# x tiles 0 to 7 in a place of their own, weight casts spread over the attention steps, and first feed-forward products inside the last ones

## The edit

Tiles 0 to 7 of x get buffers of their own (`xs`, in the later place of `fcA`), and the bias load moves behind the first x tiles. The casts wait for all eight of these tiles to be normalised, and then go one at each attention step, in smaller pieces and with rows of 1024 or 2048 elements. W_fc is split by columns instead of by rows, so that `fcA` alone serves feed-forward products 0 to 15. Fifteen of these products of the first group run in steps 28 to 32, in the same three `pD` banks, and from step 29 the scores of a step are issued ahead of the output projection of the step before. The second weights are loaded in four pieces. ScalarE copies the first four turned x tiles in place of VectorE.

```diff
+FILL = {28: 2, 29: 4, 30: 3, 31: 3, 32: 3}
+EARLY = range(29, NA)
...
+        now += [("fc", 0, fc + k) for k in range(FILL.get(i, 0))]
...
+    last = [("fc", 0, fc)] + [("o", NT - 1, nh) for nh in range(2)]
+    rest = [("fc", 0, n) for n in range(fc + 1, 32)] + [("fc", s, n) for s in range(1, NS) for n in range(32)]
...
+    sb("xs", [128, 8 * C], F32, 66560)
...
+    PIECES = (range(18, 27), range(16, 18), range(0, 16), range(27, 32))
...
+    def x_tile(t):
+        return A["xs"][:, C * t: C * t + C] if t < 8 else A["xt"][:, C * ((t - 8) % 3): C * ((t - 8) % 3) + C]
...
         for i in range(NA):
-            scores(i)
             for g in BEFORE[i]:
                 dense(g)
             turn_weights(i)
+            if i + 1 in EARLY:
+                scores(i + 1)
             for g in AFTER[i]:
                 dense(g)
             if i + 8 < NT:
                 turn_xn_tile(i + 8)
             attend(i)
+            if i + 1 < NA and i + 1 not in EARLY:
+                scores(i + 1)
...
-        for t in range(3):
+        for t in range(4):
             load_x(t)
-        E.dma_start(A["bo"][:], bout_d).then_inc(d_c, 16)
-        for t in range(NT):
+        for t in range(1, NT):
+            if t == 5:
+                E.dma_start(A["bo"][:], bout_d).then_inc(d_bo, 16)
             if t + 3 < NT:
                 E.wait_ge(v_xn, t + 1)
                 load_x(t + 3)
...
-        for kc in range(4):
-            E.dma_start(A["fcA"][:, FF * kc: FF * (kc + 1)], wfcT_d[128 * kc: 128 * (kc + 1), :]).then_inc(d_fa, 16)
...
-        for b in range(8):
-            E.dma_start(wpr_sc[512 * b: 512 * (b + 1), :],
-                        wprojT_d[512 * b: 512 * (b + 1), :]).then_inc(d_cast, 16)
...
+        def step_begins(i):
+            E.wait_ge(p_d, done_with(BEFORE[i][0]))
...
+        E.wait_ge(v_xn, 8)
+        for b in range(4):
+            step_begins(b)
+            E.dma_start(fcA[:, 2 * b: 2 * b + 2, :], fc_src[:, 2 * b: 2 * b + 2, 0: FF // 2]).then_inc(d_fa, 16)
+
+        for b in range(8):
+            step_begins(4 + b)
+            k0, c0 = 2 * (b // 2), 1024 * (b % 2)
+            E.dma_start(fc_sc[:, k0: k0 + 2, c0: c0 + 1024],
+                        fc_src[:, k0: k0 + 2, FF // 2 + c0: FF // 2 + c0 + 1024]).then_inc(d_cf, 16)
+        for b in range(16):
+            step_begins(12 + b)
+            E.dma_start(pr_sc[:, 2 * b: 2 * b + 2, :], pr_src[:, 2 * b: 2 * b + 2, :]).then_inc(d_cp, 16)
```

More of the change, by code:

```diff
@@ L77, in dup_width @@
     return 128 - 16 * s
+FILL = {28: 2, 29: 4, 30: 3, 31: 3, 32: 3}
+EARLY = range(29, NA)
 def dense_order():
     first = [("qk", 0, h) for h in range(16)] + [("v", i, nh) for i in range(4) for nh in range(2)]
-    before, after = [], []
+    before, after, fc = [], [], 0
     for i in range(NA):
@@ L89, in dense_order @@
             now += [("qk", s + 1, 4 * j + h) for h in range(4)]
+        now += [("fc", 0, fc + k) for k in range(FILL.get(i, 0))]
+        fc += FILL.get(i, 0)
         before.append(now)
         after.append([("o", i - 2, nh) for nh in range(2)] if i >= 2 else [])
[L92 to L97, removed]
+    last = [("fc", 0, fc)] + [("o", NT - 1, nh) for nh in range(2)]
+    rest = [("fc", 0, n) for n in range(fc + 1, 32)] + [("fc", s, n) for s in range(1, NS) for n in range(32)]
+    return first, before, after, last, rest
+FIRST, BEFORE, AFTER, LAST, REST = dense_order()
+DENSE = FIRST + [g for i in range(NA) for g in BEFORE[i] + AFTER[i]] + LAST + REST
 DENSE_AT = {g: n for n, g in enumerate(DENSE)}
@@ L104 @@
     COUNT.append((_e, _done[_e]))
-ACT_DENSE, DVE_DENSE = _done["act"], _done["dve"]
 def done_with(g):
@@ L138, in build_program @@
     st_sc = nc.dram_tensor("st_sc", [L, C], BF16, kind="Internal").ap()
-    wfc_sc = nc.dram_tensor("wfc_sc", [C // 2, FF], BF16, kind="Internal").ap()
+    wfc_sc = nc.dram_tensor("wfc_sc", [C, FF // 2], BF16, kind="Internal").ap()
     wpr_sc = nc.dram_tensor("wpr_sc", [FF, C], BF16, kind="Internal").ap()
@@ L182, in build_program @@
     sb("fcB", [128, 4 * FF], BF16, 1024)
-    sb("prA", [128, 16 * C], BF16, 33792)
+    sb("hsb", [128, 32 * 512], BF16, 33792)
     sb("xnc", [128, 2 * 4096], BF16, 99328)
-    sb("hsb", [128, 32 * 512], BF16, 115712)
+    sb("prA", [128, 16 * C], BF16, 115712)
     sb("prB", [128, 16 * C], BF16, 148480)
@@ L208, in sem @@
         return stack.enter_context(nc.semaphore("s_" + name))
-    d_c, d_wo, d_xs, d_fa, d_fb, d_cast = (sem("d_" + n) for n in ("c", "wo", "xs", "fa", "fb", "cast"))
+    d_c, d_bo, d_wo, d_xs, d_fa, d_fb, d_cf, d_cp = (
+        sem("d_" + n) for n in ("c", "bo", "wo", "xs", "fa", "fb", "cf", "cp"))
+    d_x0 = [sem("d_x0%d" % n) for n in range(8)]
     d_w = [sem("d_w%d" % n) for n in range(6)]
@@ L214, in build_program @@
     d_st = [sem("d_st%d" % n) for n in range(2)]
-    d_p = [sem("d_p%d" % n) for n in range(3)]
+    d_p = [sem("d_p%d" % n) for n in range(4)]
     d_xn = [sem("d_xn%d" % n) for n in range(2)]
@@ L219, in build_program, with x_landed @@
     d_o = [sem("d_o%d" % n) for n in range(3)]
-    p_d, p_s, p_t, p_o, p_h, p_y = (sem("p_" + n) for n in ("d", "s", "t", "o", "h", "y"))
-    a_d, a_e, a_ln, a_rs, a_pt, a_ot, a_rl, a_g = (
-        sem("a_" + n) for n in ("d", "e", "ln", "rs", "pt", "ot", "rl", "g"))
+    p_d, p_s, p_t, p_o, p_y = (sem("p_" + n) for n in ("d", "s", "t", "o", "y"))
+    a_d, a_e, a_ln, a_rs, a_pt, a_ot, a_g = (
+        sem("a_" + n) for n in ("d", "e", "ln", "rs", "pt", "ot", "g"))
     v_me, v_d, v_va, v_xn, v_xt, v_sm, v_cd, v_pw, v_dup, v_h, v_ac, v_ot = (
         sem("v_" + n) for n in ("me", "d", "va", "xn", "xt", "sm", "cd", "pw", "dup", "h", "ac", "ot"))
-    FC_FIRST = list(range(0, 8)) + list(range(16, 32)) + list(range(8, 16))
+    PIECES = (range(18, 27), range(16, 18), range(0, 16), range(27, 32))
+    FC_FIRST = [fc for piece in PIECES for fc in piece]
     def fc_order(s):
         return FC_FIRST if s == 0 else list(range(32))
+    def x_tile(t):
+        return A["xs"][:, C * t: C * t + C] if t < 8 else A["xt"][:, C * ((t - 8) % 3): C * ((t - 8) % 3) + C]
+    def x_landed(t):
+        return (d_x0[t], 16) if t < 8 else (d_x[(t - 8) % 3], 16 * ((t - 8) // 3 + 1))
     def tensor_engine(E):
@@ L262, in dense @@
                                   start=(kc == 0), stop=(kc == 7))
+                elif kind == "fc":
+                    if kc == 0 and part == 0:
+                        E.wait_ge(d_xn[w % 2], 16 * (w // 2 + 1))
+                    if kc == 0 and w == 0 and part in (0, 16):
+                        E.wait_ge(d_fa if part == 0 else d_fb, 64)
+                    w0 = 2048 * kc + 128 * (part % 16)
+                    x0 = 4096 * (w % 2) + 512 * kc
+                    mm = E.matmul(bank[:], A["fcA" if part < 16 else "fcB"][:, w0: w0 + 128],
+                                  A["xnc"][:, x0: x0 + 512], start=(kc == 0), stop=(kc == 7))
                 else:
@@ L321, in attend @@
             mm.then_inc(p_o, 1)
-        E.wait_ge(d_c, 48)
+        E.wait_ge(d_c, 32)
         for t in range(4):
@@ L327, in tensor_engine @@
             dense(g)
-            if n in (3, 7, 11, 15):
-                turn_xn_tile(4 + n // 4)
+            if n in (4, 7, 10, 13):
+                turn_xn_tile(4 + (n - 4) // 3)
+        scores(0)
         for i in range(NA):
-            scores(i)
             for g in BEFORE[i]:
@@ L339, in tensor_engine @@
             attend(i)
+            if i + 1 < NA and i + 1 not in EARLY:
+                scores(i + 1)
         for g in LAST:
             dense(g)
-        E.wait_ge(v_d, DVE_DENSE)
         for s in range(NS):
[L346 to L360, removed]
+            for g in REST:
+                if g[1] == s:
+                    dense(g)
             for tt in range(4):
@@ L368, in tensor_engine @@
                             E.wait_ge(v_h, 32 * s + (fc + 1 if s > 0 else max(fc_order(0)[:k + 1]) + 1))
-                        if m == 0 and fc in (0, 16, 8):
-                            E.wait_ge(d_p[{0: 0, 16: 1, 8: 2}[fc]], 16)
+                        if m == 0:
+                            for n, piece in enumerate(PIECES):
+                                if fc == piece[0]:
+                                    E.wait_ge(d_p[n], 16)
                         h0 = 512 * fc + 128 * tt
@@ L386, in evacuate @@
                 dst = (qr if part < 8 else kr)[:, part % 8, 512 * (w % 2): 512 * (w % 2) + 512]
+            elif kind == "fc":
+                if 32 * w + part >= 4:
+                    E.wait_ge(v_h, 32 * w + part - 3)
+                dst = A["hrl"][:, 512 * (part % 4): 512 * (part % 4) + 512]
             else:
@@ L391, in evacuate @@
                 dst = A["vr"][:, c0: c0 + 512]
-            E.activation(dst, pD[n % 3][:], AF.Copy).then_inc(a_d, 1)
+            E.activation(dst, pD[n % 3][:], AF.Relu if kind == "fc" else AF.Copy).then_inc(a_d, 1)
         def rstd(t):
@@ L399, in rstd, with take_xn @@
```

(127 more changed lines are left out.)

## The program it belongs to

```python
xn = layernorm(x)                               # x: 8 x 4096 x 1024, f32
qkv = xn @ w_qkv                                # 1024 x 3072; 8 heads of 128
win = qkv[:, starts[:, None] + arange(4)]       # windows of 4 rows, step 2
attn = softmax(q @ k^T * C**-0.5)               # 4 x 4 in each window and head
y = (attn @ v) @ w_out + b_out
s = scatter_add of y onto the rows of its window
h = square(relu(xn @ W_fc^T))                   # 4096 wide
m = h @ W_proj^T
g = silu(mean of 5 leaky integrate-and-fire spikes driven by m)
out = x + s * g
```

## Baseline

| | |
|---|---|
| time, median | 1613.58 us |
| span of the profiled execution | 1614.1 us (slowest of 8 cores, 1608.7 to 1614.1 us) |
| TensorE matmul busy | 1424.0 us (88%), 7274 matmuls |
| VectorE, ScalarE busy | 649.9 us (40%), 389.4 us (24%) |
| mean granted TensorE clock | 0.954 on the slowest core |
| DMA | 123.57 MB, 77 GB/s over the span |
| an x tile, issue to landing | 3.8 us (median of 32) |
| a cast of W_proj to scratch, issue to landing | 182.6 us (median of 8) |

### Profiler output for the unedited kernel

How to read it: one execution, slowest core, us unless ns; L and a number is a source line. 1 busy time by engine, 2 the same in 40 slices (tenths; PEclk the granted TensorE clock), 3 DMA queues, 4 the chain that set the end, 5 groups by cost and what they waited for, 6 DMA issues and landing times.

```text
span 1614.1 us, 20382 instructions; the slowest of 8 cores (1608.7 to 1614.1 us)
## 1 busy us (share of the span) xinstructions
PE 1424.0 (88%) x7274; PEld 674.7 (42%) x7274; DVE 649.9 (40%) x1172; ACT 389.4 (24%) x654; POOL 19.6 (1%) x34
## 2 busy tenths in 40 slices
PE   1991019999999999669999999999999999999997
PEld 0440005555545554334444444444444444444443
DVE  2330005454545442332452542633624525426335
ACT  0330003333333333213113022031131230220310
POOL 3000000000000000000000000000000000000000
PEclk9996559999999999789999999999999999999998
DMA  9999972122122020534130220210311302201102
GB/s 186 202 173 111 112 105 72 53 73 79 47 79 72 15 98 14 176 92 131 29 119 10 71 86 1 92 65 1 124 34 49 109 1 86 72 1 66 66 1 92
DMA packets 44144, 123.57 MB, mean 77 GB/s; under 512 B 3472, under 2 KB 17936, under 8 KB 41616
## 3 DMA queue, kind: packets, MB, share of 16 engines
q1 hardware_dynamic: 32944, 84.54, 15.7%
q0 software_dynamic: 11104, 37.75, 15.0%
HBM read 113.89 MB, written 46.14 MB: 99 GB/s over the span
## 4 chain that ended last, share of the span: by engine, by line
PE 87%; another core or an unknown queue 7%; DVE 3%; DMA 2%; issue 1%; ACT 1%; SPq 0%; DVEq 0%; ACTq 0%
PE pD L358 27%; PE pO L373 14%; PE pS L373 14%; PE pD L252 14%; PE pD L270 8%; PE pD L261 7%; PE pT L308 1%; DMA xt<-x 1%; PE pS L297 1%; PE pS L294 1%; DMA bo<-b_out 1%; PE pO L319 1%; PE pT L282 1%; DVE cc L517 0%
## 5 line engine op out<-in xcount | busy, mean ns | idle before, releaser
L252 PE MATMUL pD<-xnT,wq 128*128 128x512 bf16 x1024 | 230.7, 384 | 113.7 <-ACT kr L392 106.7
L358 PE MATMUL pD<-xnc,fcA 128*128 128x512 bf16 x1024 | 262.8, 379 | 1.2 <-DVE stt L566 1.2
L358 PE MATMUL pD<-xnc,fcB 128*128 128x512 bf16 x1024 | 262.8, 379 | 0.0
L462 ACT ACTIVATE hrl<-pD 128x512 bf16<-128x512 f32 x256 | 152.8, 597 | 353.2 <-PE pD L358 346.7
L598 DVE TENSOR_TENSOR hsb<-hrl 128x512 bf16<-128x512 bf16 x256 | 107.8, 424 | 303.4 <-ACT hrl L462 294.7
L252 PEld LDWEIGHTS pD<-xnT,wq 128*128 128x128 bf16 x1024 | 100.8, 99 | 237.1 <-issue 119.9
L358 PEld LDWEIGHTS pD<-xnc,fcA 128*128 128x128 bf16 x1024 | 100.1, 98 | 122.3 <-issue 1.7
L358 PEld LDWEIGHTS pD<-xnc,fcB 128*128 128x128 bf16 x1024 | 100.2, 98 | 120.8
L270 PE MATMUL pD<-wo,oT 128*128 128x512 bf16 x512 | 126.3, 404 | 1.3 <-ACT oT L423 1.3
L566 DVE SCALAR_TENSOR_TENSOR stt<-bo,pD 128x512 bf16<-128x512 f32 x60 | 41.3, 688 | 196.2 <-PE pD L270 196.2
L261 PE MATMUL pD<-wq,xnT 128*128 128x512 bf16 x528 | 118.8, 379 | 0.1
(11 more groups left out here) (58 smaller groups left out, 888.9 us busy)
## 6 DMA issues: line engine op xcount, KB each, us to landing
xt<-x SPq DMA_DIRECT2D x32, 512.0 KB, 3.8
xi<-x SPq DMA_DIRECT2D x32, 512.0 KB, 4.8
out<-xi SPq DMA_DIRECT2D x32, 512.0 KB, 3.0
wpr_sc<-w_projT POOLq DMA_DIRECT2D x8, 1024.0 KB, 182.6
xn_sc<-xnT SPq DMA_DIRECT2D x8, 1024.0 KB, 5.0
st_sc<-stt SPq DMA_DIRECT2D x32, 256.0 KB, 2.1
xnc<-xn_sc SPq DMA_DIRECT2D x8, 1024.0 KB, 8.2
sti<-st_sc SPq DMA_DIRECT2D x32, 256.0 KB, 4.8
```

The source lines that it names most:

```text
L252: mm = E.matmul(bank[:], A["wq"][:, base: base + 128], xnT[:, kc, c0: c0 + 512], start=(kc == 0), stop=(kc == 7))
L358: mm = E.matmul(pD[n % 3][:], A["fcA" if kc < 4 else "fcB"][:, w0: w0 + 128], A["xnc"][:, x0: x0 + 512], start=(kc == 0), stop=(kc == 7))
L462: E.activation(A["hrl"][:, h0: h0 + 512], pD[n % 3][:], AF.Relu).then_inc(a_rl, 1)
```

## Measured

Run time went down by 9.1%.

The changed kernel takes 1465.55 us (median of 4 runs, 1464.88 to 1467.6) against 1613.3 us measured beside it: the ratio is 0.909, with a 95% interval of 0.9075 to 0.9102.

What follows compares the result with a forecast made beforehand. TensorE was taken to bound the kernel, busy 1424.0 of 1614.1 us, so only its idle or slow-clock time could be won. 1613.6 - 13 (start) - 101 (stall) - 36 (last steps) gave about 1463 us, range 1447 to 1488.

Steps and rivals of the forecast that it cites:

- the stall: At 124 us VectorE waits 107.1 us for one x tile; eight x places, one cast per step: gain 101 us.
- the last attention steps: From 646.40 to 718.20 us: feed-forward groups fill gaps and keep the clock up, scores issued earlier; gain 36 us.
- the start: Before the first projection (43.82 us): bias off path, four x tiles at once, start near 31 us; gain about 13 us.
- The 6 us that the prediction kept back: In the first attention steps: 6 us of waits left, as four 1 MB casts compete with x and w_out.
- The way to no gain: Short-record casts so slow that each of 28 steps waits about 6 us for x, projection weights late too: about 1640 us.

## Looking back

### Why the prediction was right, and which of its terms were not

The total was forecast as 1463 us and came out at 1465.6 us. The sum held because two terms that were too small (the stall by 9 us, the last attention steps by 3) made up for one that was wrong (the start, 11.5 us too much). That the total is off by less than 3 us is luck.

**The stall, forecast gain 101 us, measured about 110 us: size nearly right, reason incomplete.** The main cause of the measured gain is that TensorE no longer stands 107 us in the third attention step for an x tile that the weight casts hold up. The prediction put this down to the depth of the cast queue and to the eight x places. The runs show that it takes both a deep queue and long records. With the old casts to scratch cut into rows of 1024 elements and nothing else changed, the kernel took 1523.4 us; with the old long records, but one cast per attention step, 1509.7 us; either cure is enough, without any extra x place (before: 1612.9). With the extra places, but unpaced and with W_proj in long records, a wait of 59.8 us came back and the kernel took 1526.6 us, where short records gave 1476.6. So the places aren't what cured it; they hold tiles 0 to 7 alone, and more places for the later tiles weren't tried.

How long records hold up a load shows in the kernel before from 124 to 200 us: the cast queue moved 373 packets of 21.9 KB and SyncE's queue 372 packets of 1.0 KB, one for one, so that SyncE's queue got 0.38 of 8.54 MB. In the changed kernel with its casts unpaced and W_proj in long records it was 304 to 303. The Trainium skill, DMA: Bandwidth & Descriptors, section on queues, rings and completion order, says that a DMA engine goes round between the queues that have work and changes only at packet boundaries. The trace agrees: 373 packets to 372.

The 1 KB packets were not those of the x tile itself. They belong to a store of normalised rows, 1 MB, that was issued 3.5 us ahead of the tile on the same queue; it landed after 149.6 us, and the tile 3 us behind it. With shorter casts the first four such stores took 34.0 us in the median (44.8 at most), with paced casts 6.8 us (18.9 at most). Whether moving the store behind the x tiles, or storing in longer records, would have been a cure by itself was not tested.

The 6 us that the prediction kept back for casts competing with x and w_out in the first steps weren't needed: of the x tiles issued from 60 us on, half landed within 4.7 us, and the latest after 20.0 us, and TensorE waited for none of them. The other 3 us are matmuls right behind the stall, which ran at a lower clock there (8 matmuls in 3.57 us, later in 1.73).

**The start, forecast gain 13 us, measured 1.5 us: this step failed.** The prediction took the bias and the first x tiles for what bounds the start, and named the query weights in half a sentence without a price. The first product did start 20 us earlier (24.0 instead of 43.8 us), but TensorE then waited 14.1 us for the query, key and value weights in three waits, at a mean granted clock of 0.79 around the last two, and the first scores came at 88.5 instead of 90.0 us. The DMA engines were full in this stretch (their queues' shares add up to 103% from 0 to 75 us), so x loaded earlier is weights loaded later: the last piece took 68.0 us instead of 60.5. With the old start put back into the changed kernel (three x tiles, then the bias, and the engines wait for it) it took 1459.3 us, 6 us less than with the new one, with no wait for these weights, the last piece of which took 63.6 us. So the bias off the path and the earlier x loads, taken together, cost about 6 us. The other changes at the start (first copies on ScalarE, another order of statistics, turns placed elsewhere between the products) must then be worth about 7, as the first scores came at 82.9 us in that run and at 90.0 us in the kernel before. Nearly all of this is there before the first product: TensorE waited 7.04 us for a copy by VectorE in the kernel before, and 1.26 us for the same copy by ScalarE in that run. The copies and the order were not tried one by one.

**The last attention steps, forecast gain 36 us, measured 39.4 us: right in mechanism and nearly in size.** The prediction named the filled gaps, the clock kept up and the earlier scores, but no split. It put TensorE's own work in these steps at 28 us and waits and slow clock at 44, of which it counted 36. The work is 33.1 us (six output projections, and two value products that step 28 still has), so 39.4 us were there to gain, and the changed kernel, where TensorE is busy for all 60.7 us of this stage, gained all of them. Without the fifteen products, all else as changed, the kernel took 1486.8 us: they are worth 21.2 us. What else changed in these steps, above all the earlier scores, gives the other 18: without the products TensorE's waits for VectorE's softmax weights were 13.7 us, where the kernel before had 24.4. No run took out the earlier scores alone. In the changed kernel the granted clock is 1.00 from 540 to 620 us; before, it was 0.73 to 0.91 from 640 to 720 us, and the same 16 matmuls took 5.3 us where they now take 3.45.

**The way to no gain** was that casts in short records would be slow and make each step wait. A cast of 0.5 MB to scratch landed after 6.9 us in the median, in steps of 14 to 16 us, and TensorE waited for x in no step. Nor were short records slow when they were all queued at once (1476.6 us): from 90 to 240 us they brought 15.25 MB in 150 us, 102 GB/s, as the long ones did (10.91 MB in 108 us, 101 GB/s), and the other queue moved 6.84 MB beside them.

### What to carry to other kernels

Before pacing or rebuffering a load that comes late, divide each queue's bytes by its packets in the stretch of the stall, and look what stands ahead of the load in its own queue. Here a background cast in packets of 21 KB held a store in packets of 1 KB, and the x tile behind it, for 150 us; cutting the rows of the casts to 1024 elements gave 89 us back without another change. Where the start of a kernel is full of DMA, an earlier load can move the wait to another transfer, as here: look for the transfer that lands last. Gaps of a latency-bound stage can be worth more than their idle time: without the products in them TensorE idled 14.1 us from step 28 to the feed-forward, at a mean granted clock of 0.88, and filling them gave 21.2 us, at 1.00.

### What I had not expected of the hardware

- Long and short records moved the casts at the same rate (101 and 102 GB/s written), but beside the short ones SyncE's queue moved 6.84 MB in 150 us, and beside the long ones 1.53 MB in 108 us.
- The start that lets TensorE begin 13 us earlier makes the kernel 6 us slower: 1465.6 against 1459.3 us.
- The victim of the long casts changes: VectorE waited 107.1 us for an x tile in the kernel before, and 69.2 us for a store of 256 KB in the changed kernel with its casts unpaced and W_proj in long records. Both stood on SyncE's queue behind the 1 MB store of normalised rows.
- While both had work, the two queues moved packet for packet, whatever the packets' size: 373 of 21.9 KB to 372 of 1.0 KB.
